# Twelve opening loads of a streamed matrix, taken from the row-major matrix with rows 16 KB apart in place of contiguous pieces

## The chip, the core and the metric

The kernel runs on one core of a Trainium2 chip. The metric is the device time of one execution, in microseconds. The reference and both kernels work in float32 data; the products are made in float32r, a form that TensorE multiplies in one pass.

## The reference

`adj` is a 4096 x 4096 float32 matrix A, `x` is 4096 x 128, `evals` has 4096 numbers and `t` is one number. Cut to what is computed:

```python
x_spec = einsum('nk,nc->kc', A, x)             # A^T x
coefs  = exp(-evals * max(t, 1e-8))[:, None]
out    = einsum('nk,kc->nc', A, coefs * x_spec) # A (coefs * A^T x)
x      = layernorm(x + out, axis=-1, eps=1e-5)
```

A is dense to the kernel and is needed twice: once summed over its rows, once over its columns. Each pass reads 64 MB, so 128 MB cross from HBM to the core.

## The kernel before, in words

A matrix product in float32 precision is made from three float32r products. Every block of A is split into a rounded part `a_hi` (ScalarE, L233) and the remainder `a_lo` (VectorE, L300); x, and later y = coefs * A^T x, are split in the same way. TensorE adds `a_hi`·`x_hi` (L458), `a_hi`·`x_lo` (L461) and `a_lo`·`x_hi` (L469) in one PSUM bank.

**Units.** A is streamed in 128 units of 1 MB: 128 partitions with four pieces (T = 4) of 512 columns (W = 512), so 8 KB in each partition. Units 0 to 63 belong to the first product, 64 to 127 to the second. A unit has 12 matmuls of 128 x 512, three for each piece.

**The first 48 units** (`HEAD`) cover the left 3072 columns of A: six column blocks (`WIDE = 6`) are summed side by side in six PSUM banks, row tile by row tile. Piece i of unit u is number 4u + i in the order "row tile 0, column blocks 0 to 5; row tile 1, column blocks 0 to 5; ...". Units 0 to 11 (`FINE = 12`) therefore are the 48 pieces of row tiles 0 to 7. The host lays the array `a_wide` out in this order.

**Pieces of a load.** Unit 0 comes in four DMAs of 256 KB, units 1 to 11 in two DMAs of 512 KB each, every later unit in one of 1 MB (`pieces`). Up to unit 31 the split, too, is made in halves (`steps`).

**Queues and order.** SyncE issues all DMAs, in the order of the units. `raw` has six buffers (`RAW = 6`), so the load of unit u waits until VectorE has made the remainder of unit u - 6 (L205). `a_hi` and `a_lo` have three buffers each (`SPLIT = 3`): ScalarE's rounding of unit u waits for its data and for TensorE's use of unit u - 3. VectorE follows ScalarE, TensorE follows both, piece by piece. x is loaded between the units in seven parts of growing size (L178; `X_ENDS`, `x_due`), always from an array of 128 rows of 4096 numbers: each part takes a slice of columns of every row, so the rows that it reads are 16 KB apart. The part n is due at unit 1, 6, 12, 18, 24 and 36 and is issued two units ahead (the first of these right behind unit 0). The turned x that is added before the layernorm is loaded the same way, in four parts of 512 KB, with units 60 to 63 (L184).

After unit 47, sums are turned on TensorE and scaled into y; the second product then runs over `a_rows`, and each block of its rows is turned, normed and stored.

Of the kernel before, what the change touches and what calls it, by code (L numbers as in the profile page):

```python
# [10 lines left out]
P = 128  # L11
N = 4096
C = 128
W = 512
T = 4
UNIT = T * W
# [4 lines left out]
WIDE = 6  # L21
TILES = N // P
HEAD = TILES * WIDE // T
FINE = 12
# [9 lines left out]
T_MIN = 1e-8  # L34


def build(nc, x, x_turned, a_wide, a_cols, a_rows, evals, t, out):
    ctx = ExitStack()
    with ctx:
        def sb(name, shape, dt=F32):  # L40
# [60 lines left out]
        def pieces(u):  # L101

            return T if u == 0 else 2 if u < FINE else 1
# [12 lines left out]

        def source(u, h):

            if u < HEAD:
                size = P * UNIT // pieces(u)  # L120
                at = u * P * UNIT + h * size
                return a_wide[at:at + size].rearrange("(p n) -> p n", p=P)
            return a_cols[u - HEAD] if u < PHASE else a_rows[u - PHASE]

        def loads(u, h):
# [19 lines left out]
        def head(u, i):  # L145

            return divmod(u * T + i, WIDE)
# [28 lines left out]
        def _(sp):  # L176
# [21 lines left out]
            for u in range(UNITS):  # L198
                done = u - RAW - SPLIT - PHASE
                if done > PER_BLOCK and done % PER_BLOCK == 2:  # L200
                    store(done // PER_BLOCK - 1)
                if u >= RAW:
                    sp.wait_ge(lo_ready, made(u - RAW))
                for h in range(pieces(u)):
                    sp.dma_start(raw[:, u % RAW, cols(u, h)], source(u, h)).then_inc(raw_loaded[u % RAW][h], 16)  # L205
                for n in x_due(1) if u == 0 else x_due(u + 2):
                    load_x(n)
                if u >= PHASE - T and u < PHASE - T + X_PARTS:
                    load_x_turned(u - PHASE + T)
                if u == 20:  # L210
                    sp.dma_start(coef[:], evals).then_inc(evals_loaded, 16)
                    sp.dma_start(t_col[:], t.rearrange("(a b) -> a b", a=1).to_broadcast([P, 1]))\
                        .then_inc(t_loaded, 16)
# [330 lines left out]
```

## Time and profile before

| what | value |
|---|---|
| median of 3 runs | 374.12 us |
| the 3 runs | 374.12, 744.98, 373.51 us |
| the profiled execution's own time | 373.36 us |
| its span in the trace | 371.6 us |
| TensorE busy (matmuls) | 362.8 us, 98% of the span |
| VectorE, ScalarE busy | 331.2 us (89%), 270.1 us (73%) |
| moved by DMA | 140.82 MB, mean 379 GB/s |
| share of DMA on the chain that ended last | 7% |

The span is the time between the first and the last instruction of the traced execution; 1.76 us of its own time lie outside. The three runs hold one of twice the time; the median does not depend on it. Engines are named PE (matmul), PEld (weight load), ACT (ScalarE), DVE (VectorE) and SP (SyncE). L233 is line 233 of the kernel. A busy share of DMA is that of 16 DMA engines, and it can come out a little over 1.

### The profile page before, as it was taken

How to read it: one execution, taken by the hardware profiler on the slowest of the kernel's cores; microseconds unless marked ns; L12 is line 12 of the kernel's file. 1: busy time of each engine (PE TensorE's matmuls, PEld its weight loads, DVE VectorE, ACT ScalarE, POOL GpSimd, SP SyncE). 2: the span in 40 equal slices, each digit the busy share in tenths (PEclk: the TensorE clock that was granted, in tenths of full speed). 3: DMA queues.
4: the chain of work that ended last, by engine and by line, in shares of the span. 5: the costliest groups of instructions: out<-in, count | busy, mean ns of one | idle time of the engine just before them, and what ended most of it. 6: DMA issues, size and time to landing. Idle time of an engine off the chain costs nothing.

```text
span 371.6 us, 4351 instructions
## 1 busy us (share of the span) xinstructions
PE 362.8 (98%) x1615; PEld 297.6 (80%) x1615; DVE 331.2 (89%) x316; ACT 270.1 (73%) x220; POOL 0.7 (0%) x6
## 2 busy tenths in 40 slices
PE   8899999999999999999999999999999999999993
PEld 6678788878888888888888888888888888888882
DVE  3888889899789987999989998999999899998973
ACT  4887778787687768889977777767767667677640
POOL 0000000000000000000000000000000000000000
PEclk9999999999999999999999999999999999999998
DMA  7999999999999999999999999999999999999700
GB/s 253 414 411 409 422 421 410 424 421 422 420 422 421 422 419 422 413 377 424 421 420 400 421 362 390 411 360 423 342 405 404 374 422 304 428 391 390 317 2 28
DMA packets 23637, 140.82 MB, mean 379 GB/s; under 512 B 2880, under 2 KB 3392, under 8 KB 8768
## 3 DMA queue, kind: packets, MB, share of 16 engines
q1 hardware_dynamic: 23616, 140.54, 94.4%
q8 instruction: 13, 0.21, 0.2%
q14 instruction: 8, 0.07, 0.0%
HBM read 138.43 MB, written 2.10 MB: 378 GB/s over the span
## 4 chain that ended last, share of the span: by engine, by line
PE 87%; DMA 7%; SPq 2%; DVE 2%; ACT 1%; issue 1%; DVEq 0%
PE ps_acc L458 28%; PE ps_acc L469 28%; PE ps_acc L461 28%; DMA raw<-in_a_wide 7%; PE ps_turn L437 2%; SPq L205 2%; DVE a_lo L300 1%; ACT a_hi L233 1%; SPq L178 0%; DVE rows L368 0%; DVE stat L337 0%; DVE x_lo L292 0%; PE ps_turn L446 0%; DVE sums L332 0%; DVE mean_var L345 0%
## 5 line engine op out<-in xcount | busy, mean ns | idle before, releaser
L300 DVE TENSOR_TENSOR a_lo<-raw,a_hi 128x2048 fp32r<-128x2048 f32 (+2 forms) x162 | 293.7, 1839 | 29.4 <-ACT a_hi L233 27.4
L233 ACT ACTIVATE a_hi<-raw 128x2048 fp32r<-128x2048 f32 (+2 forms) x162 | 250.2, 1559 | 72.2 <-PE ps_acc L461 42.2
L458 PE MATMUL ps_acc<-a_hi,x_hi 128*128 128x512 f32 x256 | 101.8, 398 | 1.6 <-ACT a_hi L233 1.5
L458 PE MATMUL ps_acc<-a_hi,y_hi 128*128 128x512 f32 x256 | 100.4, 392 | 0.0
L461 PE MATMUL ps_acc<-a_hi,x_lo 128*128 128x512 f32 x256 | 100.2, 392 | 0.0
L461 PE MATMUL ps_acc<-a_hi,y_lo 128*128 128x512 f32 x256 | 99.7, 389 | 0.0
L469 PE MATMUL ps_acc<-a_lo,x_hi 128*128 128x512 f32 x256 | 69.4, 391 | 0.0
L469 PE MATMUL ps_acc<-a_lo,y_hi 128*128 128x512 f32 x256 | 68.5, 389 | 0.0
L458 PEld LDWEIGHTS ps_acc<-a_hi,x_hi 128*128 128x128 f32 x256 | 48.4, 189 | 14.0 <-issue 2.6
L469 PEld LDWEIGHTS ps_acc<-a_lo,x_hi 128*128 128x128 f32 x256 | 48.0, 188 | 10.8 <-DVE a_lo L300 0.9
L461 PEld LDWEIGHTS ps_acc<-a_hi,x_lo 128*128 128x128 f32 x256 | 48.5, 190 | 9.7
L469 PEld LDWEIGHTS ps_acc<-a_lo,y_hi 128*128 128x128 f32 x256 | 48.1, 188 | 10.0
L458 PEld LDWEIGHTS ps_acc<-a_hi,y_hi 128*128 128x128 f32 x256 | 48.1, 188 | 9.8
L461 PEld LDWEIGHTS ps_acc<-a_hi,y_lo 128*128 128x128 f32 x256 | 48.1, 188 | 9.8
L259 ACT ACTIVATE std<-mean_var,eps_col 128x4 f32<-128x4 f32 x8 | 2.4, 298 | 15.2 <-DVE mean_var L345 15.2
L249 ACT ACTIVATE y_hi<-ps_turn,coef 128x128 fp32r<-128x128 f32 x32 | 9.2, 370 | 5.6 <-PE ps_turn L437 5.6
L368 DVE TENSOR_SCALAR rows<-ps_turn,mean_var,rstd 128x128 f32<-128x128 f32 x30 | 10.3, 404 | 0.3
L437 PEld LDWEIGHTS ps_turn<-ident,sums 128*128 128x128 f32 x60 | 7.4, 139 | 1.9
L309 DVE SCALAR_TENSOR_TENSOR y_lo<-ps_turn,coef,y_hi 128x128 fp32r<-128x128 f32 x32 | 9.0, 343 | 0.0
L437 PE MATMUL ps_turn<-ident,sums 128*128 128x128 f32 x60 | 9.0, 271 | 0.0
L241 ACT ACTIVATE sums<-ps_acc 128x512 f32<-128x512 f32 x8 | 4.9, 607 | 3.3 <-PE ps_acc L469 3.3
L292 DVE TENSOR_TENSOR x_lo<-x_raw,x_hi 128x512 fp32r<-128x512 f32 (+3 forms) x7 | 5.3, 761 | 2.1 <-ACT x_hi L224 2.1
(25 smaller groups left out, 34.3 us busy)
## 6 DMA issues: line engine op xcount, KB each, us to landing
raw<-in_a_rows SPq DMA_DIRECT2D x64, 1024.0 KB, 8.6
raw<-in_a_wide SPq DMA_DIRECT2D x36, 1024.0 KB, 12.1
raw<-in_a_cols SPq DMA_DIRECT2D x16, 1024.0 KB, 10.0
raw<-in_a_wide SPq DMA_DIRECT2D x22, 512.0 KB, 12.5
x_raw<-in_x_turned SPq DMA_DIRECT2D x4, 512.0 KB, 9.5
out<-rows SPq DMA_DIRECT2D x7, 256.0 KB, 8.2
raw<-in_a_wide SPq DMA_DIRECT2D x4, 256.0 KB, 3.4
x_raw<-in_x SPq DMA_DIRECT2D x2, 512.0 KB, 12.7
```

Source lines behind the costliest of these rows:

```text
L205: sp.dma_start(raw[:, u % RAW, cols(u, h)], source(u, h)).then_inc(raw_loaded[u % RAW][h], 16)
L233: nc.scalar.activation(a_hi[:, u % SPLIT, span(u, h)], raw[:, u % RAW, span(u, h)], ACT.Copy)\
L241: nc.scalar.activation(sums[:, b % 2], ps_acc[:, bank(b)], ACT.Copy).then_inc(sums_ready, 1)
L249: y = nc.scalar.activation(y_hi[:, k * C:(k + 1) * C], ps_turn[:, m], ACT.Copy, scale=coef[:, k:k + 1])
L292: nc.vector.tensor_tensor(x_lo[:, x_cols(n)], x_raw[:, x_cols(n)], x_hi[:, x_cols(n)].bitcast(F32), ALU.subtract).then_inc(x_lo_ready, 1)
L300: nc.vector.tensor_tensor(a_lo[:, u % SPLIT, span(u, h)], raw[:, u % RAW, span(u, h)], a_hi[:, u % SPLIT, span(u, h)].bitcast(F32), ALU.su ...
L309: y = nc.vector.scalar_tensor_tensor(out=y_lo[:, k * C:(k + 1) * C], in0=ps_turn[:, m], scalar=coef[:, k:k + 1], in1=y_hi[:, k * C:(k + 1) ...
L368: return nc.vector.tensor_scalar(rows[:, g % 2, m], src, mean_var[:, m, 0:1], rstd[:, m:m + 1], ALU.subtract, ALU.mult)
L437: last = nc.tensor.transpose(ps_turn[:, m], sums[:, b % 2, m * P:(m + 1) * P], ident[:])
L458: nc.tensor.matmul(acc, side_hi[:, tile], part, start=k == 0, stop=False)
L461: mm = nc.tensor.matmul(acc, side_lo[:, tile], part, start=False, stop=False)
L469: mm = nc.tensor.matmul(acc, side_hi[:, k * C:(k + 1) * C], a_lo[:, u % SPLIT, i * W:(i + 1) * W], start=False, stop=k == TILES - 1)
```

## The change

In the kernel before, `a_wide` holds the pieces of all 48 units in the order in which they are loaded. A DMA of unit 0 to 11 reads one contiguous stretch of 256 or 512 KB: 2 KB or 4 KB for each partition, one behind the other.

In the changed kernel the first 1024 rows of A lie in HBM as they are, in an array `a_head` of 1024 rows of 16 KB. The same DMA reads the same numbers out of it: 128 rows, 2 KB (unit 0) or 4 KB (units 1 to 11) of each, and the starts of two rows are 16 KB apart. Two pieces that are loaded together are always neighbours in a row tile, because 6 is even. From unit 12 on `a_wide` is contiguous as before. The numbers that arrive, their places in `raw`, the number, size and order of the DMAs and all instructions of the other engines stay as they are; of the instructions, only the tensor that 26 DMAs read has another name.

```diff
-def build(nc, x, x_turned, a_wide, a_cols, a_rows, evals, t, out):
+def build(nc, x, x_turned, a_head, a_wide, a_cols, a_rows, evals, t, out):
...
         def source(u, h):
 
+            if u < FINE:
+                parts = T // pieces(u)
+                m, b = head(u, h * parts)
+                return a_head[m * P:(m + 1) * P, b * W:(b + parts) * W]
             if u < HEAD:
-                size = P * UNIT // pieces(u)
-                at = u * P * UNIT + h * size
-                return a_wide[at:at + size].rearrange("(p n) -> p n", p=P)
+                return a_wide[u - FINE]
             return a_cols[u - HEAD] if u < PHASE else a_rows[u - PHASE]
...
-    parts = adj[:, :WIDE * W].reshape(TILES, P, WIDE, W).transpose(0, 2, 1, 3).reshape(HEAD, T, P, W)
-    wide = []
-    for u in range(HEAD):
-        n = T if u == 0 else 2 if u < FINE else 1
-        wide.extend(parts[u, h * T // n:(h + 1) * T // n].transpose(1, 0, 2).ravel() for h in range(n))
+    parts = adj[:, :WIDE * W].reshape(TILES, P, WIDE, W).transpose(0, 2, 1, 3).reshape(HEAD, T, P, W)[FINE:]
     laid = {
...
-        "a_wide": np.concatenate(wide),
+        "a_head": np.ascontiguousarray(adj[:FINE * T // WIDE * P]),
+        "a_wide": np.ascontiguousarray(parts.transpose(0, 2, 1, 3).reshape(HEAD - FINE, P, UNIT)),
```

## Rows read from the trace of the kernel before

**Rows 1.** Page: busy time; DMA busy tenths in 40 slices; packets.

```profile
PE 362.8 (98%) x1615; PEld 297.6 (80%) x1615; DVE 331.2 (89%) x316; ACT 270.1 (73%) x220; POOL 0.7 (0%) x6
...
DMA  7999999999999999999999999999999999999700
...
DMA packets 23637, 140.82 MB, mean 379 GB/s; under 512 B 2880, under 2 KB 3392, under 8 KB 8768
```

**Rows 2.** Chain of waits, 0 to 46 us: start us, us, what.

```profile
26.84 13.79 DMA raw<-in_a_wide
40.65 1.07 ACT a_hi L233
```

**Rows 3.** Chain of waits, whole span, same columns.

```profile
82.30 0.91 PE ps_acc L469 x4
...
139.42 0.91 PE ps_acc L469 x4
```

**Rows 4.** Timeline, weight loads, 37 to 45 us: start us, us, what [idle before <-releaser].

```profile
40.10 0.87 PEld L469 LDWEIGHTS ps_acc<-a_lo,x_hi 128*128 128x128 f32 x4
41.82 0.19 PEld L458 LDWEIGHTS ps_acc<-a_hi,x_hi 128*128 128x128 f32 x1 [0.86 <-issue]
```

**Rows 5.** Timeline, ScalarE, 3 to 60 us, same columns.

```profile
10.56 1.06 ACT L233 ACTIVATE a_hi<-raw 128x1024 fp32r<-128x1024 f32 x1 [0.20 <-DMA raw<-in_a_wide]
...
18.23 1.07 ACT L233 ACTIVATE a_hi<-raw 128x1024 fp32r<-128x1024 f32 x1 [0.22 <-DMA raw<-in_a_wide]
20.36 1.06 ACT L233 ACTIVATE a_hi<-raw 128x1024 fp32r<-128x1024 f32 x1 [1.06 <-DMA raw<-in_a_wide]
...
34.95 1.06 ACT L233 ACTIVATE a_hi<-raw 128x1024 fp32r<-128x1024 f32 x1 [0.22 <-DMA raw<-in_a_wide]
36.89 1.06 ACT L233 ACTIVATE a_hi<-raw 128x1024 fp32r<-128x1024 f32 x1 [0.88 <-DMA raw<-in_a_wide]
...
40.65 2.01 ACT L233 ACTIVATE a_hi<-raw 128x1024 fp32r<-128x1024 f32 x2 [0.91 <-DMA raw<-in_a_wide]
```

**Rows 6.** Timeline, ScalarE, 56 to 175 us, same columns.

```profile
66.35 2.01 ACT L233 ACTIVATE a_hi<-raw 128x1024 fp32r<-128x1024 f32 x2 [0.49 <-DMA raw<-in_a_wide]
70.11 2.01 ACT L233 ACTIVATE a_hi<-raw 128x1024 fp32r<-128x1024 f32 x2 [1.75 <-DMA raw<-in_a_wide]
...
77.56 2.02 ACT L233 ACTIVATE a_hi<-raw 128x1024 fp32r<-128x1024 f32 x2 [0.47 <-DMA raw<-in_a_wide]
...
92.46 1.92 ACT L233 ACTIVATE a_hi<-raw 128x2048 fp32r<-128x2048 f32 x1 [0.48 <-DMA raw<-in_a_wide]
...
97.47 1.92 ACT L233 ACTIVATE a_hi<-raw 128x2048 fp32r<-128x2048 f32 x1 [0.59 <-DMA raw<-in_a_wide]
101.21 1.92 ACT L233 ACTIVATE a_hi<-raw 128x2048 fp32r<-128x2048 f32 x1 [1.82 <-DMA raw<-in_a_wide]
```

**Rows 7.** Who waited for whom, 45 to 160 us: total us, times, longest us.

```profile
ACT a_hi L233 <- DMA raw<-in_a_wide: 17.5, 28, 1.8
...
PEld ps_acc L469 <- DVE a_lo L300: 0.3, 1, 0.3
```

**Rows 8.** Timeline, DMA issues on SyncE's queue, 0 to 60 us.

```profile
1.18 1.84 SPq L205 DMA_DIRECT2D raw<-in_a_wide  x4
3.06 0.43 SPq L178 DMA_DIRECT2D x_raw<-in_x  x1
```

**Rows 9.** DMA in 0 to 10 us, in 40 slices.

```profile
DMA  0000000539318999999999599899999999899999
GB/s 0 0 0 0 0 0 0 160 103 115 16 49 344 410 410 401 402 402 393 393 295 197 143 174 299 252 336 344 430 385 381 442 361 459 360 442 426 393 459 377
```

**Rows 10.** Stretches: length, busy us (count) of each engine, clock, DMA share, GB/s.

```profile
43.00:158.00 115.00, 115.00 (x514) 94.76 (x513) 103.70 (x78) 90.53 (x81) 0.00 (x0) 1.00 1.01 420
158.00:168.00 10.00, 10.00 (x50) 8.27 (x49) 9.39 (x9) 8.63 (x14) 0.00 (x0) 1.00 1.00 380
...
260.00:350.00 90.00, 90.00 (x406) 74.52 (x405) 85.43 (x91) 63.56 (x37) 0.00 (x0) 1.00 0.99 386
```

## The prediction, made before the changed kernel was run

> **What bounds the kernel now.** I read the busy shares first, then the chain that ended last, then, for the one stretch that the change touches, the timeline of the engine that waits for the loads.
>
> TensorE is busy for 362.8 of 371.6 us [rows 1], so over most of the span nothing but its own work counts: its chain steps through a unit in (139.42 - 82.30) / 21 = 2.72 us [rows 3]. But the DMA engines are at 90% or more of every slice except the first and the last few [rows 1]. Both are near their limit, and one must ask which of them is late at which place. The chain answers: until 40.65 us it runs through loads of `a_wide`, then through ScalarE's rounding, and from 41.7 us on through TensorE [rows 2]. The weight loads show the size of this last wait: the four `a_lo` loads of unit 11 start at 40.10 and are through at 40.97, the first one of unit 12 starts at 41.82 after 0.86 us of idle time [rows 4]. After that the data of a unit comes every (92.46 - 77.56) / 6 = 2.48 us [rows 6], TensorE takes 2.72, and loads fall no further behind. ScalarE still waits 17.5 us in total for DMA between 45 and 160 us, but TensorE's weight loads wait only 0.3 us there, for VectorE [rows 7]. So the first 13 units are bound by DMA, and the time at which unit 12 has landed, 40.65 us, is carried to the end one for one.
>
> The changed loads are exactly those ahead of unit 12: 4 of 256 KB and 22 of 512 KB, 12 x 1.05 = 12.6 MB. **Each per cent that they lose or gain is at once on the path**; that is why the change is worth costing although it touches a tenth of the bytes.
>
> **The change part by part.**
>
> *Number and size of the packets: nothing.* Between 2 KB and 8 KB the page counts 8768 - 3392 = 5376 packets [rows 1]. One packet for each row of a load gives the same: 28 loads of 512 KB (22 of A, 2 of x, 4 of the turned x) have 128 x 28 = 3584 packets of 4 KB, and 14 of 256 KB (4 of A, 3 of x, 7 stores) 1792 of 2 KB. A contiguous stretch is thus already cut into one packet for each partition; the strided read has the same cuts. The issue costs the same as well: x, which is strided, takes 0.43 us on SyncE's queue, the four contiguous loads of unit 0 take 1.84 with the gaps between them, 0.46 for each [rows 8]. Unit 0 gates the start, so those would count in full if they grew.
>
> *The address pattern: the only real term.* The trace of before already has loads with exactly the new pattern, because x is an array of 128 rows of 16 KB. ScalarE starts each rounding when its data lands (it waits for DMA before each of these), so the distance of two starts is the price of what was loaded between them.
> - Contiguous 512 KB, 4 KB packets: from 10.56 to 18.23 us six steps, 7.67 / 6 = 1.278 us each [rows 5].
> - Strided 512 KB, 4 KB packets at a pitch of 16 KB: from unit 22 to 23 the distance is 70.11 - 66.35 = 3.76 us, of which the unit's own load is 2.48; x took 1.28. The second such part of x: 101.21 - 97.47 = 3.74, so 1.26 [rows 6].
> - Strided 256 KB, 2 KB packets: 20.36 - 18.23 - 1.28 = 0.85 us, and 36.89 - 34.95 - 1.28 = 0.66 [rows 5]. A contiguous one has no price of its own in the trace; half of 1.278, 0.64, is its estimate.
>
> So the 22 halves of units 1 to 11 change by 22 x (1.26 to 1.28 - 1.278) = -0.4 to 0.0 us, the four quarters of unit 0 by 4 x (0.66 to 0.85 - 0.64) = +0.1 to +0.8 us. Sum: -0.3 to +0.8. I take 0.0: the rows for 4 KB packets, nearest in size and pattern, say no difference within their own scatter, and 0.66 is the quieter of the two prices for 2 KB, being taken well after the start.
>
> *What the x loads do not show* is many strided loads in a row: they stand alone between contiguous ones. The nearest stretch is 158 to 168 us, where four strided loads of the turned x alternate with contiguous units. There 380 GB/s were moved at a DMA share of 1.00, against 420 at 1.01 before it [rows 10]. If the whole shortfall, 40 GB/s for 10 us = 0.40 MB, was the price of these four, they lost 0.40 / 420 GB/s = 0.95 us, 0.24 us each, and 24 equivalents (12.6 MB) lose 5.7 us. That is the upper bound. Against it: 260 to 350 us shows 386 GB/s at a share of 0.99 [rows 10] with no strided load at all; it is simply the rate at which TensorE takes units, 1.05 MB / 2.72 us = 386 GB/s, once the six buffers are full. I keep 5.7 for the range.
>
> *The lower bound.* If strided loads landed earlier, TensorE could use at most its idle time ahead of unit 12, 0.86 us [rows 4], before its own pace of 2.72 us binds, and a little more if the first two units came sooner. I put -1.2 us as the end of the range (an estimate: 0.86 and the 0.3 us by which one later weight load waits in [rows 7], as the size of another such wait).
>
> **Sum:** own time of the profiled execution 373.36 + 0.0 = 373.4 us. The median of the runs shown is 0.76 above that profiled execution, so in the metric it is 374.1 us.
>
> **The rivals.**
>
> *No difference* (0.74). For it: the two prices of 512 KB strided, 1.26 and 1.28 against 1.278. Time 374.1, with -0.3 to +0.8 from the sum 373.8 to 374.9.
>
> *A mild loss from strided loads in a row* (0.14). Mechanism: one at a time they hide in a queue of contiguous ones, but 26 in a row touch, at any moment, only one 4 KB column of every 16 KB in HBM, and 16 engines meet there. For it: the shortfall at 158 to 168 us; against it: the same shortfall without strided loads. Between +1 and +5.7 us, so 375 to 379.8, likeliest near the low end, 376. The Trainium skill, "DMA: Bandwidth & Descriptors", section "Latency and other measured facts", speaks against the change: it tells of full-rate copies that fall when the row pitch is a large power of two, 207 of 214 GB/s at 512 KiB and half at 4 MiB, and supposes that streams in lock-step meet in the same channels. An estimate from that page: even the 3% of its 512 KiB row would be 0.03 x 30 = 0.9 us here; at 16 KB, this case's x loads show none of it.
>
> *A gain at the start* (0.08). Between 5 and 7 us the DMA engines are at a share of 0.9 or more but move only 143 to 344 GB/s, against 400 before [rows 9]. Summed over its eight slices of 0.25 us this is a shortfall of 0.29 MB, 0.7 us. If it comes from the contiguous pieces being read out of one narrow stretch of HBM, the spread reads lose it, and up to 0.86 us reach the end. Time 373.2, at most 372.9.
>
> *Slower by over 2%* (0.04). The same dip, read the other way: in the queue at that time is the second part of x, issued at 3.06 us behind unit 0 [rows 8], and this is the first larger strided load of the kernel, 192 KB. If the 0.7 us are the price of a strided load with a cold path to its rows, a full unit costs 1.05 / 0.197 x 0.7 = 3.7 us, twelve of them 45 us, and the time is about 419 us. It decides from 7.5 / 24 = 0.31 us for each 512 KB on, a quarter above 1.278. Against it: all later parts of x are strided too and pay nothing of the sort [rows 5, 6]. If only part of it is true, the loss is in the rival above.
>
> *That the change doesn't do what it says* would be no difference too; its packets are then the same as before. It has no chance of its own.
>
> **How the numbers follow.** Predicted is the time of the likeliest case, 374.1 us. The range takes the first case whole, the gain at the start down to 372.7 (372.9 and a little for the scatter of medians; the three runs shown have 373.51 and 374.12), and the mild loss up to 377.3, a little over half of its span; left out are the upper end of that rival and the slow one. 2% of 374.1 is 7.5 us, about what a measurement of this kernel can tell from no change. No case reaches a gain of that size, since TensorE has no idle time for it: faster 0.01. Slower: 0.04 for the dip, and 0.01 for a mild loss beyond its bound: 0.05. Within 2%: 0.94.
>
> **What would show it.** In the profile after: ScalarE's roundings of units 1 to 4 at distances of 1.28 us (1.6 or more would mean the slow case, 1.32 to 1.5 the mild one); unit 12 rounded from 40.65 us, within 0.8; one idle time of 0.9 us ahead of its first weight load; 2.72 us for each unit after it; DMA at 405 to 415 GB/s between 10 and 40 us. The rival of a gain would show 400 GB/s between 5 and 7 us, too, and unit 1 rounded before 9.3 us. The forecast would be wrong through a step that I can't see here: a rate of strided reads that depends on how many follow one another, or on where the new array lies.

## The result and the profile after

| | before | changed |
|---|---|---|
| median of 15 runs | 373.75 us | 374.62 us |
| lowest | 373.17 us | 373.99 us |
| ratio of the two | | 1.0026, 95% interval 1.0016 to 1.0036 |
| own time of the profiled execution | 373.36 us | 376.15 us |
| its span | 371.6 us | 374.4 us |

One run of each kernel took far longer (744.98 and 527.81 us), and such runs are left out of every ratio and difference from here on; without them the two medians are 373.68 and 374.62 us.

The changed kernel is slower by 0.9 us. That is small, but the interval lies clear of 1. The predicted time, 374.1 us, is 0.5 us off and the result lies inside the range; "no difference" was still the wrong forecast.

The two profiled executions are 2.8 us apart, three times the difference of the medians. The one of before, 373.36 us, is among the fastest of its kernel, the changed one, 376.15 us, among the slowest. So the 2.8 us have to be split before they are explained.

The page of the changed kernel, busy times, granted clock and the group of TensorE's first products with the idle time ahead of it:

```profile
PE 362.6 (97%) x1615; PEld 298.0 (80%) x1615; DVE 331.4 (89%) x316; ACT 270.1 (72%) x220; POOL 0.7 (0%) x6
...
PEclk9899999999999999999999999999999999999997
...
L460 PE MATMUL ps_acc<-a_hi,x_hi 128*128 128x512 f32 x256 | 101.8, 398 | 4.6 <-ACT a_hi L235 4.5
```

The busy time is that of before (362.8 us). TensorE's idle time ahead of the first product pass's `a_hi` matmuls is 4.6 us, where the page of before gave 1.6, and the second digit of the clock is an 8. Both point to the start. The chain of waits between 0 and 46 us (start us, us, what), which answers to [rows 2]:

```profile
10.03 13.39 DMA raw<-in_a_head
...
28.66 14.78 DMA raw<-in_a_wide
...
43.46 1.07 ACT a_hi L235
```

It has the same shape, but unit 12 is rounded at 43.46 us and not at 40.65: the whole 2.8 us are there ahead of it. ScalarE's timeline (start us, us, what, [idle before <-releaser]) shows where:

```profile
4.30 0.63 ACT L235 ACTIVATE a_hi<-raw 128x512 fp32r<-128x512 f32 x1 [1.37 <-DMA raw<-in_a_head]
6.59 1.97 ACT L235 ACTIVATE a_hi<-raw 128x512 fp32r<-128x512 f32 x3 [1.65 <-DMA raw<-in_a_head]
...
11.23 1.06 ACT L235 ACTIVATE a_hi<-raw 128x1024 fp32r<-128x1024 f32 x1 [0.76 <-DMA raw<-in_a_head]
12.52 1.06 ACT L235 ACTIVATE a_hi<-raw 128x1024 fp32r<-128x1024 f32 x1 [0.23 <-DMA raw<-in_a_head]
...
29.83 1.06 ACT L235 ACTIVATE a_hi<-raw 128x1024 fp32r<-128x1024 f32 x1 [0.21 <-DMA raw<-in_a_head]
32.64 1.06 ACT L235 ACTIVATE a_hi<-raw 128x1024 fp32r<-128x1024 f32 x1 [1.75 <-DMA raw<-in_a_head]
33.92 1.06 ACT L235 ACTIVATE a_hi<-raw 128x1024 fp32r<-128x1024 f32 x1 [0.22 <-DMA raw<-in_a_head]
...
43.46 2.01 ACT L235 ACTIVATE a_hi<-raw 128x1024 fp32r<-128x1024 f32 x2 [0.90 <-DMA raw<-in_a_wide]
```

- Unit 1 is rounded from 11.23 us. Before it was 9.30 (the line is below), so it is 1.93 us late. From there on halves follow at 12.52 - 11.23 = 1.29 us, the old distance [rows 5].
- Between two halves of units 8 and 9 lie 32.64 - 29.83 = 2.81 us. That is 0.85 us more than a gap of the same kind in the trace of before, and 1.93 + 0.85 = 2.8. ScalarE's timeline of the kernel before:

```profile
9.30 1.06 ACT L233 ACTIVATE a_hi<-raw 128x1024 fp32r<-128x1024 f32 x1 [0.71 <-DMA raw<-in_a_wide]
...
28.03 1.06 ACT L233 ACTIVATE a_hi<-raw 128x1024 fp32r<-128x1024 f32 x1 [0.22 <-DMA raw<-in_a_wide]
29.99 2.19 ACT L233 ACTIVATE a_hi<-raw 128x1024 fp32r<-128x1024 f32 x2 [0.90 <-DMA raw<-in_a_wide]
32.39 1.06 ACT L233 ACTIVATE a_hi<-raw 128x1024 fp32r<-128x1024 f32 x1 [0.21 <-DMA raw<-in_a_wide]
```

Here 29.99 - 28.03 = 1.96 us.

The second gap does not follow the layout. It begins at 27.5 to 30 us in 12 of the 19 traces of this case and is missing in 7: it is 2.80 us in the run with only unit 0 strided and absent (1.29) in that with units 1 to 11 strided. The rate does not drop with it either: from 28 to 33 us these two traces move 406 GB/s each, the changed kernel 407, the kernel before 404. What makes the gap is open. In the four traces with the earliest unit 1 (from 8.95, 9.03, 9.11 and 9.30 us) the distance is 2.80, 2.34, 2.20 and 1.96 us, so a part of a good start is lost again there, and unit 12 does not follow unit 1 one for one. What is left as an effect of the change is the first delay. The bytes moved in the first 10 us, in 40 slices, answer to [rows 9]:

```profile
DMA  0000000544995697899899999786947899999999
GB/s 0 0 0 0 0 0 2 150 119 115 369 213 90 156 180 221 311 344 361 328 361 344 356 338 354 236 178 158 221 184 270 320 344 350 344 426 360 395 416 360
```

Before, the engines moved about 400 GB/s from 3.0 to 5.0 us and had one dip behind that. Here they are at 90 to 221 GB/s from 3.0 to 4.0, at about 345 up to 6.25 and have the dip then; some of the time they aren't even busy (digits 4, 7, 8). From 10 us on the rate is that of before. The stretches (length, busy us of PE, PEld, DVE, ACT, POOL, clock, DMA share, GB/s) and the weight loads:

```profile
12.00:15.00 3.00, 2.57 (x6) 2.11 (x7) 2.56 (x3) 2.40 (x3) 0.00 (x0) 0.50 1.02 418
15.00:20.00 5.00, 5.00 (x22) 4.07 (x22) 4.79 (x4) 4.25 (x4) 0.00 (x0) 0.96 1.03 412
20.00:40.00 20.00, 20.00 (x89) 16.49 (x89) 17.32 (x15) 14.51 (x15) 0.00 (x0) 1.00 1.03 412
```

```profile
12.40 0.29 PEld L460 LDWEIGHTS ps_acc<-a_hi,x_hi 128*128 128x128 f32 x1 [2.88 <-issue]
...
44.63 0.19 PEld L460 LDWEIGHTS ps_acc<-a_hi,x_hi 128*128 128x128 f32 x1 [0.85 <-issue]
```

From 20 to 40 us 412 GB/s are moved, which the trace of before had as well (409 and 415 in its two halves). TensorE has a new wait of 2.88 us ahead of unit 1 (1.33 before), and behind it a stretch at half clock, 1.2 GHz instead of 2.4. In this trace the wait ahead of unit 12 is the old one, 0.85 us. The weight load of the kernel before that starts unit 1:

```profile
10.47 0.19 PEld L458 LDWEIGHTS ps_acc<-a_hi,x_hi 128*128 128x128 f32 x1 [1.33 <-issue]
```

### The profile page after: what moved, and what is told of

Read it like the earlier page. It is cut to its first block, busy times and chain, and to the rows that moved or that the text cites. A ratio compares the mean times of both kernels' runs of the same rounds, so it can differ in the third digit from the quotient of the medians.

```text
span 374.4 us, 4351 instructions
## 1 busy us (share of the span) xinstructions
PE 362.6 (97%) x1615; PEld 298.0 (80%) x1615; DVE 331.4 (89%) x316; ACT 270.1 (72%) x220; POOL 0.7 (0%) x6
## 4 chain that ended last, share of the span: by engine, by line
PE 86%; DMA 8%; SPq 2%; DVE 2%; ACT 1%; issue 1%; DVEq 0%
PE ps_acc L460 28%; PE ps_acc L463 28%; PE ps_acc L471 28%; DMA raw<-in_a_wide 4%; DMA raw<-in_a_head 4%; SPq L207 2%; PE ps_turn L439 2%; DVE a_lo L302 1%; ACT a_hi L235 1%; SPq L180 0%; DVE rows L370 0%; DVE stat L339 0%; DVE x_lo L294 0%; PE ps_turn L448 0%; DVE sums L334 0%
```

## The experiments

All differences are between the median of a kernel (8 to 12 runs) and that of the kernel before, run beside it on the same chip; behind them stand the ratio and its 95% interval. The ratio is estimated from all the runs, so it need not be the quotient of the two medians: 1.0012, for example, is 0.45 us, where the medians of that pair differ by 0.21. A tenth of a per cent is 0.37 us. One traced execution can be a microsecond off, so the verdicts rest on the medians, and a trace shows only what kind of thing happens.

**Which loads?** The full change again, two kernels that divide it, and one that only moves the contiguous data. The edits, against the kernel before:

```diff
 # unit 0 alone: host lays out a_head as in the change, a_wide as before
+            if u == 0:
+                parts = T // pieces(u)
+                m, b = head(u, h * parts)
+                return a_head[m * P:(m + 1) * P, b * W:(b + parts) * W]
 # units 1 to 11 alone: the same, with
+            if 1 <= u < FINE:
...
 # contiguous, in an array of its own
-                at = u * P * UNIT + h * size
-                return a_wide[at:at + size].rearrange("(p n) -> p n", p=P)
+                at = (u if u < FINE else u - FINE) * P * UNIT + h * size
+                return (a_head if u < FINE else a_wide)[at:at + size].rearrange("(p n) -> p n", p=P)
```

The full change:

> The changed kernel once more, beside the kernel before on the same chip, as the measure for the three others. Theory S (the start): the strided reads cost only while the DMA engines come up to speed, in unit 0 and the first half of unit 1; from there on each 512 KB takes 1.28 us as before. Expected 0.9 us over the kernel before (the first measurement: medians 374.62 and 373.75), ScalarE's rounding of unit 1 starts 0.7 to 2 us later than 9.30 us. Theory D (drip): each of the 22 loads of 512 KB costs some 0.04 us more; the same total, but unit 1 starts at 9.3 to 9.6 us. Theory P (place): the loss comes from where the arrays lie in HBM, not from the pitch; says nothing else here.

Measured: +1.10 us (1.0030, 1.0020 to 1.0040). Unit 1 is rounded from 10.06 us in its trace.

Unit 0 alone:

> Only unit 0 (four loads of 256 KB, rows of 2 KB) is read strided; units 1 to 11 are contiguous as in the kernel before. Theory S: most of the 0.9 us is here, +0.5 to +1.2 us. Theory D: 4 small loads of 26, under +0.1 us. Theory P: the new array is there too, so about the +0.9 us of the full change.

Measured: +0.05 us (1.0000, 0.9991 to 1.0010). Theory S had its main loss here and missed.

Units 1 to 11 alone:

> Units 1 to 11 are read strided, unit 0 is contiguous as in the kernel before. Theory S: between 0 and +0.4 us (the first half of unit 1 is still in the slow start). Theory D: +0.8 to +0.9 us. Theory P: +0.9 us.

Measured: +1.03 us (1.0026, 1.0015 to 1.0036), the whole loss. Its number is the one that theory D (drip) gave. But the trace shows the sign of S: unit 1 is late, and the steps between the loads are the old ones. ScalarE with unit 0 alone strided, then with units 1 to 11:

```profile
8.95 1.06 ACT L237 ACTIVATE a_hi<-raw 128x1024 fp32r<-128x1024 f32 x1 [1.30 <-DMA raw<-in_a_wide]
10.23 1.06 ACT L237 ACTIVATE a_hi<-raw 128x1024 fp32r<-128x1024 f32 x1 [0.22 <-DMA raw<-in_a_wide]
11.50 1.06 ACT L237 ACTIVATE a_hi<-raw 128x1024 fp32r<-128x1024 f32 x1 [0.21 <-DMA raw<-in_a_wide]
```

```profile
10.52 1.06 ACT L237 ACTIVATE a_hi<-raw 128x1024 fp32r<-128x1024 f32 x1 [1.02 <-DMA raw<-in_a_head]
11.79 1.06 ACT L237 ACTIVATE a_hi<-raw 128x1024 fp32r<-128x1024 f32 x1 [0.21 <-DMA raw<-in_a_head]
13.07 1.06 ACT L237 ACTIVATE a_hi<-raw 128x1024 fp32r<-128x1024 f32 x1 [0.23 <-DMA raw<-in_a_head]
```

The same contiguous data in another place:

> All loads contiguous as in the kernel before, but units 0 to 11 lie in an array of their own ahead of the rest: same pattern, another place. Theories S and D: 0 (within 0.3 us). Theory P: +0.5 us or more.

Measured: +0.21 us (1.0012, 1.0001 to 1.0024). The median says a small part, but the interval reaches to 0.9 us, so this run alone does not rule the place out. The pitches of 12 and 20 KB further on speak against it: they too are read from an array of their own, and the medians move by +0.07 and +0.04 us.

**Which of units 1 to 11?** The condition is `u == 1`, then `3 <= u < FINE`.

> Only unit 1 (two loads of 512 KB) is read strided. Theory S, the start: the loss of the full change, 1.0 us, arises in the loads that run in the first 8 to 9 us, so at least a third of it, +0.3 to +0.9 us, stays with this one unit. Theory D, each strided load of units 1 to 11 pays its share: 2 of 22, +0.1 us.

Measured: +0.65 us (1.0019, 1.0008 to 1.0031): by the medians two loads of the 26 carry about two thirds of the loss; the interval allows a third, and all of it.

> Units 3 to 11 are read strided, units 0 to 2 are contiguous. Theory S: 0 (within 0.3 us); ScalarE starts unit 1 at 9.0 to 9.5 us as in the kernels with contiguous units 1 and 2. Theory D: 18 of 22 loads, +0.8 us.

Measured: -0.09 us (1.0000, 0.9991 to 1.0008). Eighteen strided loads in a row, 9.4 MB, cost nothing that can be measured (0.3 us at most, by the interval), where theory D had +0.8. This ends theory D. ScalarE's timeline shows the change from one array to the other in one stretch:

```profile
9.03 1.06 ACT L237 ACTIVATE a_hi<-raw 128x1024 fp32r<-128x1024 f32 x1 [1.37 <-DMA raw<-in_a_wide]
...
11.59 1.06 ACT L237 ACTIVATE a_hi<-raw 128x1024 fp32r<-128x1024 f32 x1 [0.19 <-DMA raw<-in_a_wide]
12.87 1.06 ACT L237 ACTIVATE a_hi<-raw 128x1024 fp32r<-128x1024 f32 x1 [0.22 <-DMA raw<-in_a_wide]
14.15 1.06 ACT L237 ACTIVATE a_hi<-raw 128x1024 fp32r<-128x1024 f32 x1 [0.21 <-DMA raw<-in_a_head]
15.43 1.06 ACT L237 ACTIVATE a_hi<-raw 128x1024 fp32r<-128x1024 f32 x1 [0.21 <-DMA raw<-in_a_head]
16.71 1.06 ACT L237 ACTIVATE a_hi<-raw 128x1024 fp32r<-128x1024 f32 x1 [0.22 <-DMA raw<-in_a_head]
```

12.87 is the last contiguous half (the releaser is `in_a_wide`), 14.15 the first strided one. The steps are 1.28, 1.28, 1.28 us. So a strided load costs nothing here once the queue runs, and theory S holds in a narrower form: the price is paid at the start, for the loads of unit 1 (whether unit 2 pays too is not shown), and not for unit 0, though that comes first.

**Which pitch?** The array of the full change with fewer or more columns; nothing else changes.

```diff
-        "a_head": np.ascontiguousarray(adj[:FINE * T // WIDE * P]),
+        "a_head": np.ascontiguousarray(adj[:FINE * T // WIDE * P, :3072]),                # 12 KB
+        "a_head": np.pad(adj[:FINE * T // WIDE * P], ((0, 0), (0, cols - 4096))),         # 17, 20, 24, 64 KB
```

> As the full change, but the row-major array holds only the 3072 columns that are read, so the rows are 12 KB apart, no power of two, and the array is exactly the bytes that are read. Theory A (aliasing at power-of-two pitches): the loss goes, 0 to +0.2 us. Theory R (reach: what costs is how wide a stretch of HBM is touched for the first time in the first microseconds): 128 rows span 1.5 MB in place of 2, so most of the loss stays, +0.5 to +1.0 us.

Measured: +0.07 us (1.0006, 0.9994 to 1.0018). By the median the loss is gone.

> As the full change, but every row is padded so that the rows are 64 KB apart. Theory A: a larger power of two, so more loss, and in every load: the distance of two roundings of 512 KB rises above 1.28 us, +1.5 us or more in total. Theory R: a row tile spans 8 MB in place of 2; more loss at the start, +1.5 to +5 us, with the distances unchanged at 1.28 us once the start is over, if new rows later cost nothing.

Measured: +0.89 us (1.0021, 1.0012 to 1.0030), as much as at 16 KB. Four times the stretch of memory costs no more, so theory R (reach) falls; but theory A had expected more loss in every load, and that did not come either:

```profile
10.11 1.06 ACT L235 ACTIVATE a_hi<-raw 128x1024 fp32r<-128x1024 f32 x1 [1.77 <-DMA raw<-in_a_head]
11.38 1.06 ACT L235 ACTIVATE a_hi<-raw 128x1024 fp32r<-128x1024 f32 x1 [0.22 <-DMA raw<-in_a_head]
12.67 1.06 ACT L235 ACTIVATE a_hi<-raw 128x1024 fp32r<-128x1024 f32 x1 [0.23 <-DMA raw<-in_a_head]
```

Unit 1 is late, the halves behind it come every 1.27 and 1.29 us. Theory A is left with the part "power of two", and only at the start.

> As the full change, with every row padded from 16 to 20 KB: no power of two, but not compact either (a row tile spans 2.5 MB and 8 KB of each 20 lie unread). The 12 KB pitch left +0.1 us of the 1.0. Theory A' (the power of two costs, but only while the engines start together): +0.0 to +0.3 us here, unit 1 rounded from 9.0 to 9.5 us. Theory C (compactness: bytes that lie unread between the rows cost at the start): +0.7 us or more, unit 1 from 10 us on.

Measured: +0.04 us (1.0003, 0.9993 to 1.0013). With unread bytes between the rows and still no loss, compactness is not what the 12 KB array had. But the trace doesn't bear the second half of the expectation out: unit 1 is rounded from 10.16 us in it. Unit 12, too, is rounded late in it, from 41.34 us, and yet this execution took 374.02 us, the median of the kernel before. So a late unit 1 in a single trace is no proof of a loss.

> As the full change, rows padded by only 1 KB, to a pitch of 17 KB. Theory A' (rows whose starts agree in their low address bits meet at the start): 1 KB is enough to part them, or it is not; under +0.3 us if the bits that matter lie at or below 1 KB to 8 KB, +0.7 us or more if neighbouring rows have to be 4 KB apart.

Measured: +0.36 us (1.0010, 1.0002 to 1.0019).

> As the full change, at a pitch of 24 KB, a multiple of 8 KB but no power of two: the starts take only every second 8 KB. Theory A': between the pitches of 20 and 16 KB, 0 to +0.6 us; if only powers of two count, 0 to +0.3.

Measured: +0.32 us (1.0011, 1.0002 to 1.0020). Both lie between, and neither can be told from the +0.21 us of the contiguous array in another place. Set side by side:

| pitch | difference, us | ratio, 95% interval |
|---|---|---|
| 16 KB (first measurement, again) | +0.94, +1.10 | 1.0016 to 1.0036, 1.0020 to 1.0040 |
| 64 KB | +0.89 | 1.0012 to 1.0030 |
| 24 KB | +0.32 | 1.0002 to 1.0020 |
| 17 KB | +0.36 | 1.0002 to 1.0019 |
| 20 KB | +0.04 | 0.9993 to 1.0013 |
| 12 KB | +0.07 | 0.9994 to 1.0018 |
| contiguous, own array | +0.21 | 1.0001 to 1.0024 |

The pitches that are powers of two cost 0.9 to 1.1 us, the others 0.0 to 0.4. Whether 17 and 24 KB differ from 12 and 20 is not settled.

The traces do not draw this line so sharply, with one for each kernel. From 4 to 9 us the DMA engines move 298 to 306 GB/s in the six traces that read unit 1 at a pitch of 16 or 64 KB beside the strided x, and 312 to 367 in the five that read unit 1 contiguously beside it. But it is 323 GB/s at 12 KB, 307 at 20, 294 at 17 and 322 at 24, and unit 1 is rounded from 10.64 us at 24 KB, later than in all traces at 16 and 64 KB but one. The slower start is thus shown for the strided unit 1; that the pitch decides is shown by the medians alone.

**Does x's own pitch take part?** The parts of x are put in contiguous pieces, first in the changed kernel, then in the kernel before.

```diff
-                sp.dma_start(x_raw[:, x_cols(n)], x[:, x_cols(n)]).then_inc(x_loaded[n], 16)
+                sp.dma_start(x_raw[:, x_cols(n)], x[P * C * X_ENDS[n]:P * C * X_ENDS[n + 1]].rearrange("(p n) -> p n", p=P)).then_inc(x_loaded[n], 16)
...
-        "x": np.ascontiguousarray(x.reshape(TILES, P, C).transpose(1, 0, 2).reshape(P, TILES * C)),
+        "x": np.concatenate([x.reshape(TILES, P, C)[a:b].transpose(1, 0, 2).ravel() for a, b in zip(X_ENDS, X_ENDS[1:])]),
```

> The full change, but each part of x lies in a contiguous piece of its own in HBM, so that x's 16 KB pitch is gone and A's stays. Theory A' with x as partner (the second part of x and unit 1 have the same pitch and run side by side): most of the loss goes, 0 to +0.4 us. Theory A' by A alone: +0.7 to +1.0 us as before.

Measured: +0.34 us (1.0015, 1.0004 to 1.0026). By the medians the loss is smaller by more than half; by the ratio, 0.56 us, by somewhat less, and the interval overlaps those of the full change.

> The kernel before with the parts of x contiguous: no strided load is left up to unit 59. If every load at a 16 KB pitch in the first 8 us costs, the 256 KB of x that run there cost about an eighth of 2 MB: -0.1 to -0.5 us. If only those of A cost (more rows at a time): 0.

Measured: -0.43 us (0.9990, 0.9980 to 1.0000). Since the interval touches 1, the run was repeated later:

> The kernel before with x in contiguous pieces, once more, since its first interval reached to 1.0: -0.3 to -0.5 us again, if the gain is real.

Measured: -0.07 us (0.9999, 0.9990 to 1.0008). The gain is not confirmed.

> A at a pitch of 17 KB and x in contiguous pieces: if the two effects add, the sum of the 17 KB run's difference and the -0.4 us of the pieces of x, so -0.4 to 0 us against the kernel before.

Measured: -0.26 us (0.9994, 0.9985 to 1.0003), within the expected band and not clear of zero. It is 0.62 us less than with the strided x at 17 KB, run beside it. So x laid out in pieces probably takes away a part of the loss of a strided A; that it makes the kernel before faster is not shown, and no version here beats it clearly.

The traces do show one thing that goes with the pitch of 16 KB: the dip of [rows 9]. In all but one of the sixteen traces with A's first loads or x at a pitch of 16 or 64 KB, at least one quarter of a microsecond between 4 and 9 us is under 250 GB/s (the exception is A at 24 KB with x at 16). In the three traces without such a pitch none is. The first 10 us of the repeated run of the kernel before with x in pieces:

```profile
DMA  0000000536379599988989999997999899999999
GB/s 0 0 0 0 0 0 2 168 92 188 123 270 262 188 352 418 287 303 344 393 303 401 367 367 342 385 326 301 377 352 395 344 377 360 360 361 344 393 393 410
```

The plateau of 400 GB/s is missing as well, so the mean from 4 to 9 us, 352 GB/s, is hardly above the 345 of the kernel before, in line with the gain that was not confirmed. The same trace has a price for a contiguous load of 256 KB (the part of x there):

```profile
18.69 1.06 ACT L233 ACTIVATE a_hi<-raw 128x1024 fp32r<-128x1024 f32 x1 [0.23 <-DMA raw<-in_a_wide]
20.64 1.06 ACT L233 ACTIVATE a_hi<-raw 128x1024 fp32r<-128x1024 f32 x1 [0.89 <-DMA raw<-in_a_wide]
```

It is 20.64 - 18.69 - 1.28 = 0.67 us, the 0.66 us of a strided one in [rows 5].

**How does the late start reach the end?** Eight transposes that nobody reads stand behind unit 0, in the changed kernel and in the kernel before.

```diff
             for u in range(UNITS):
                 unit(u)
+                for _ in range(8 if u == 0 else 0):
+                    nc.tensor.transpose(ps_turn[:, 0], ident[:], ident[:])
```

> The full change, with eight more transposes of the identity on TensorE right behind unit 0, 1.8 us of work that nobody reads, in the place where TensorE idles for 2.4 to 2.9 us until unit 1 is there. In the traces of the full change the granted clock falls from 2.4 to 1.2 GHz for 3.4 us after this idle time, 1.7 us of TensorE's work. Theory G (gate): the end is set by the landing of unit 12, the clock costs little; still +0.7 to +1.0 us over the kernel before, and no stretch at half clock. Theory K (clock): the half clock is what costs; +0.0 to +0.4 us.

Measured: +0.68 us (1.0023, 1.0011 to 1.0034). The stretch from 10 to 20 us and the weight loads of the profiled execution:

```profile
10.00:20.00 10.00, 9.97 (x47) 7.91 (x47) 8.20 (x8) 8.03 (x8) 0.00 (x0) 1.00 1.03 412
```

```profile
10.51 1.02 PEld L506 LDWEIGHTS ps_turn<-ident 128*128 128x128 f32 x8
...
12.81 0.19 PEld L460 LDWEIGHTS ps_acc<-a_hi,x_hi 128*128 128x128 f32 x1 [0.46 <-ACT a_hi L235]
...
42.32 0.19 PEld L460 LDWEIGHTS ps_acc<-a_hi,x_hi 128*128 128x128 f32 x1 [0.51 <-issue]
```

The clock is 1.00 where it was 0.50 for 3 us, and most of the loss is still there. (Three of the 12 runs have a mean clock under 0.9945 all the same, so the transposes do not always keep it up.) The transposes are shorter than expected (1.02 us for the eight weight loads, not 1.8). The wait ahead of unit 12 exists again, 0.51 us. The same in the kernel before:

> The same eight transposes in the kernel before. Theory G: 0, within 0.2 us, since the 0.86 us of idle time ahead of unit 12 cover them. Theory K: its runs also fall to half clock at times (a mean clock under 0.9945 in about a third of them, their median 0.2 us over the others), so -0.1 to -0.3 us.

Measured: -0.25 us (0.9993, 0.9985 to 1.0002), the number of theory K, but not clear of zero. The clock is not the main cause: the run with the strided loads should have come to +0.4 us or less if it were. The other runs say it more sharply. The 19 traces fall into two groups: nine have a stretch at half clock between 11 and 16 us and a mean clock of 0.990 to 0.993, ten have none and a mean of 0.995 or more. Parted by this mean at 0.9945, the runs give:

| | under 0.9945 | the others |
|---|---|---|
| kernel before, 142 runs | 374.08 us (53 runs) | 373.81 us (89) |
| changed kernel, 22 runs | 374.73 us (11) | 374.47 us (11) |
| difference | 0.65 us | 0.66 us |

The runs with the lower mean are 0.3 us slower in either kernel, and the loss is there in both groups.

Theory G, the gate at unit 12, is too simple as well. In the ten traces without half clock TensorE waits 0.47 to 0.89 us ahead of unit 12, so there the landing of unit 12 binds. In eight of the nine with half clock it does not wait there at all: slowed in that stretch, it is itself the later of the two, and its path comes straight from unit 1. The execution with units 1 to 11 strided is one of them: TensorE's last wait ahead of unit 12 ends before 13 us, and the span goes on for 373.2 - 41.23 = 332.0 us behind ScalarE's start on unit 12. Over the 19 traces this rest is 330.9 to 332.0 us, with half clock and without, so up to a microsecond arises behind unit 12 for reasons that are not looked into here.

## Why the prediction was right or wrong

**The bound: right for the two profiled executions, too simple in general.** In both the rest of the span behind ScalarE's start on unit 12 is the same: 371.6 - 40.65 = 374.4 - 43.46 = 330.9 us. But in eight of the 19 traces nothing waits for unit 12, and "carried to the end one for one" does not hold there.

**Number and size of the packets: right.** The page of the changed kernel counts one packet more under 512 B and the same number in each class above.

**The address pattern, 22 halves: the step that failed.** The price of 1.26 to 1.28 us was right for loads in the middle of a running queue; behind unit 1 the trace has it, and with 18 such loads in a row the median moved by -0.09 us. The working applied it to all 22. It had no row for a strided load of 512 KB in the first 9 us, and did not say that its rows for strided loads all lie after 18 us. Measured there: +0.65 us for the two loads of unit 1 and +1.0 for all of units 1 to 11, where the sum had -0.4 to 0.0. Why the start is dearer is not known; that it is these loads and this pitch is.

**Unit 0: right as taken, its range too wide.** The term was +0.1 to +0.8 us, taken as none. Alone it costs +0.05 us. The 2 KB prices of 0.66 and 0.85 us were no sign of a cost of the pitch: a contiguous load of that size took 0.67.

**The upper bound from 158 to 168 us** was no bound of anything real. Its rival, "strided loads in a row", starts at +1 us, next to what was measured, but by a mechanism that the run with units 3 to 11 refutes; that it came near is luck.

**The dip at the start** was the right place to look. The gain read it as a cost of contiguous pieces; it is missing in the three traces in which neither x nor A's first loads have a pitch of 16 or 64 KB. The slow case tied it to the strided load of x, which these traces bear out, but scaled it to every load, 45 us. The loss is paid once: about a microsecond in all, most of it with unit 1.

**The Trainium skill**, "DMA: Bandwidth & Descriptors", section "Latency and other measured facts", was cited as speaking against the change, and it did so rightly in kind: a power-of-two pitch cost more than the others, and its advice of 4 KB of padding brought the difference to +0.04 us here. The estimate of 0.9 us from its 512 KiB row met the measured size by luck: it spreads a loss of 3% over 30 us, and the loss measured here is paid with the first loads alone. The page supposes that streams in lock-step meet in the same channels. No run here shows the channels. What the runs add is that 16 KB and 64 KB cost the same, and only before the queue has settled.

**The numbers.** The range held the time, and "within 2%" came. What the forecast missed is the difference: it said none, at 0.74, where there was one of 0.26% that 15 runs can tell; that 2% is about what a measurement can tell here was wrong, too. Of the signs listed, the distances, the pace of 2.72 us, the idle time ahead of unit 12 and the rate between 10 and 40 us came as told in the profiled execution; "unit 12 rounded from 40.65 us, within 0.8" did not (43.46). In the second trace of the changed kernel it is the other way round: unit 12 from 41.34 us, and no idle time ahead of it.

**Still open:** why a pitch of 16 or 64 KB costs in the first microseconds and not later; why unit 0, earlier still, is spared; whether unit 2 pays with unit 1; how much of it x's own pitch takes part in; whether 17 and 24 KB pay a little; what makes the gap around 28 us; and where the rest of the span, 330.9 to 332.0 us, gets its scatter.

## What to carry to other kernels

A price read in the middle of a saturated queue need not hold in the first microseconds; give the loads that gate the start a term of their own, and look for rows from that time. When a matrix is read in row-major form at the start of a kernel, pad its pitch off a power of two (here 20 KB for 16) or lay the first unit or two out contiguously; for everything behind them the layout made no difference here. And when two profiled executions differ by more than the medians do, split the difference into events first, and ask of each whether the other runs have it too.

## What the runs showed of the hardware

- 512 KB in rows of 4 KB takes 1.28 us contiguous and at a pitch of 16 or 64 KB, once the DMA queue runs; with 18 of them in a row the median moved by -0.09 us. 256 KB in rows of 2 KB takes 0.67 us contiguous and 0.66 at a pitch of 16 KB.
- From 4 to 9 us of the kernel no trace reaches the 412 GB/s of later on its mean: 294 to 367 GB/s. With unit 1 at a pitch of 16 or 64 KB (and x at 16) it is 298 to 306, and the kernel takes 0.7 to 1.1 us longer.
- A gap of up to 2.8 us between two halves, around 28 to 33 us, comes and goes from execution to execution, while the DMA engines move 404 to 411 GB/s with it and without it.
- In the changed kernel's trace, after 2.88 us without work ahead of unit 1, TensorE was granted 1.2 GHz from 12 to about 15.4 us, then 2.4 again. The length of the wait alone does not decide: with 2.54 us at the same place (pitch of 20 KB) it kept 2.4 GHz in its traced execution, and with 2.11 us it fell once (the kernel before with the eight transposes) and stayed up once (the kernel before with x in pieces).
- Runs with such a stretch (mean clock under 0.9945) are 0.3 us slower, 374.08 against 373.81 us over 142 runs. In eight of the nine traces that have one, the idle time of 0.5 to 0.9 us ahead of unit 12 is gone.
